# Attention and feed-forward on eight cores: order of the feed-forward chunks, place of the quantization, causal mask of the row maxima

**Profile.** How to read it: one execution, slowest core, us unless ns; L and a number is a source line. 1 busy time by engine, 2 the same in 40 slices (tenths; PEclk the granted TensorE clock), 3 DMA queues, 4 the chain that set the end, 5 groups by cost and what they waited for, 6 DMA issues and landing times.

```text
span 3654.8 us, 31088 instructions; the slowest of 8 cores (3627.0 to 3654.8 us)
## 1 busy us (share of the span) xinstructions
PE 3384.1 (93%) x9536; PEld 1505.2 (41%) x9536; DVE 1851.1 (51%) x2946; ACT 808.8 (22%) x1035; POOL 128.4 (4%) x237
## 2 busy tenths in 40 slices
PE   5679988998899988898799999999999999999999
PEld 3234344533334333333344444444444444444443
DVE  4778777866666466663324776673013520135200
ACT  1234244313333133334111111120001100011000
POOL 0010000000000000000000000000000000000000
PEclk9879999999999999999899999999999999999998
DMA  4203402330002310001332333334122341213331
GB/s 132 81 12 119 135 12 75 104 110 12 24 35 71 100 49 1 35 35 36 130 117 95 120 123 111 116 127 139 74 75 76 113 149 61 81 70 115 122 117 61
DMA packets 85186, 307.71 MB, mean 84 GB/s; under 512 B 10144, under 2 KB 10528, under 8 KB 79776
## 3 DMA queue, kind: packets, MB, share of 16 engines
q1 hardware_dynamic: 63392, 236.50, 18.8%
q10 hardware_dynamic: 14976, 46.14, 3.8%
q0 software_dynamic: 6656, 23.07, 1.8%
HBM read 245.91 MB, written 59.77 MB: 84 GB/s over the span
## 4 chain that ended last, share of the span: by engine, by line
PE 77%; DVE 11%; DVEq 5%; issue 3%; ACT 2%; DMA 1%; SPq 0%; ACTq 0%
PE ps L670 29%; PE ps L684 17%; PE ps L570 12%; PE ps L552 5%; PE ps L601 4%; PE ps L614 3%; DVE mem L1020 3%; PE ps L531 2%; PE ps L659 2%; DVEq L893 1%; PE ps L556 1%; DVEq L995 1%; DVE mem L926 1%; DVEq L1019 1%; DVE mem L917 1%
## 5 line engine op out<-in xcount | busy, mean ns | idle before, releaser
L670 PE MATMUL ps<-mem 128*128 128x512 f32 x2816 | 1212.3, 593 | 31.8 <-DMA mem<-wuq 31.3
L670 PEld LDWEIGHTS ps<-mem 128*128 128x128 f32 x2816 | 535.8, 190 | 707.7 <-issue 707.7
L684 PE MATMUL ps<-mem 128*128 128x512 f32 x1408 | 622.7, 606 | 0.0
L570 PE MATMUL ps<-mem 128*128 128x512 f32 (+3 forms) x1280 | 545.7, 572 | 14.9 <-ACT mem L746 14.5
L1020 DVE TENSOR_REDUCE mem<-ps 128x2 f32<-128x1024 f32 (+2 forms) x320 | 340.0, 1063 | 242.4 <-PE ps L531 231.0
L684 PEld LDWEIGHTS ps<-mem 128*128 128x128 f32 x1408 | 273.5, 194 | 348.5 <-issue 348.5
L840 ACT ACTIVATE mem<-ps 128x1024 f32<-128x1024 f32 (+1 forms) x320 | 285.9, 895 | 577.7 <-PE ps L570 328.4
L1121 DVE TENSOR_TENSOR mem<-mem,ps 128x512 f32<-128x512 f32 x88 | 60.4, 687 | 680.2 <-PE ps L670 637.0
L768 ACT ACTIVATE mem<-mem 128x1024 bf16<-128x1024 f32 (+2 forms) x156 | 139.0, 891 | 971.2 <-DVE mem L917 966.0
L570 PEld LDWEIGHTS ps<-mem 128*128 128x128 f32 x1280 | 240.2, 202 | 273.2 <-issue 261.6
L552 PE MATMUL ps<-mem 64*128 64x512 f32 (+3 forms) x1280 | 313.4, 569 | 7.1 <-DVE mem L1029 4.1
(11 more groups left out here) (75 smaller groups left out, 1925.9 us busy)
## 6 DMA issues: line engine op xcount, KB each, us to landing
mem<-wgq SPq DMA_DIRECT2D x88, 512.0 KB, 3.6
mem<-wuq SPq DMA_DIRECT2D x88, 512.0 KB, 4.5
mem<-wdq SPq DMA_DIRECT2D x32, 1408.0 KB, 6.6
mem<-wq ACTq DMA_DIRECT2D x32, 512.0 KB, 3.9
mem<-wo ACTq DMA_DIRECT2D x32, 512.0 KB, 4.1
mem<-wg SPq DMA_DIRECT2D x22, 512.0 KB, 3.5
mem<-wu SPq DMA_DIRECT2D x22, 512.0 KB, 3.3
wgq<-mem SPq DMA_DIRECT2D x22, 512.0 KB, 2.7
```

Of the source, the lines that this page charges most:

```text
L570: ins = pe.matmul(A_p[:, h, off:512], v_t[:, kt, p % 2, 64 * h:64 * h + 128], probs[g % 3][:, h, off:512], start=(s == 0), stop=(s == n_st ...
L670: ins = pe.matmul(S_p[gi % 2][:, w, :], GW[gi % 2][:, w, i, :], XB[c % 2][:, i, :], start=(i == 0), stop=(i == 7))
L684: ins = pe.matmul(o_bank(di), DW[di % 2][:, i, :], hq[c % 2][:, i, :], start=(i == 0), stop=(i == NHC - 1))
```

**Timings so far.**

| what | value |
|---|---|
| time, median of 3 runs | 3881.26 us (3641.24 to 4281.6) |
| the profiled execution: time, span of its slowest core | 3656.38 us, 3654.8 us |
| PE busy, DVE busy, ACT busy | 3384.1 us (93%), 1851.1 us (51%), 808.8 us (22%) |
| DVE busy from 150 to 450 us, from 450 to 700 us | 233.15 of 300 us, 190.02 of 250 us |
| PE busy from 1900 to 3400 us | all of it but 0.6 us |
| granted PE clock, 150 to 450 us; 1900 to 3400 us | 0.88; 1.00 |
| chain of waits, first 110 us: `DMA mem<-bo` (the last constant) | 8.86 us, from 13.73 us to 22.6 us |
| start of the feed-forward (L670's first product) | 1756.92 us, after 31.26 us of idle time |

**Reference program.**

```python
x = L0_attn_x                                  # (8, 2048, 1024)
xn = layernorm(x)
# s: causal attention on xn, 16 query heads, 4 key/value heads, head size 64;
#    layernorm of its result, then out @ Wo + bo
s = attn(xn)
# fp4: per block of 16 along the last axis, scale = max(max|v|/6, 1e-12),
#      v/scale rounded to {0,.5,1,1.5,2,3,4,6}, times scale
h = silu(fp4(xn) @ fp4(w_gate).T) * (fp4(xn) @ fp4(w_up).T)     # inner size 2816
g = silu(fp4(h) @ fp4(w_down).T)
y = x + s * g
```

**Change tried.** The feed-forward takes the chunks in the order 2, 3, 0, 1. Of the 44 gate and up slices, 32 are quantized in attention, as before, and 12 at the start of the feed-forward, where each step of the first two `G` now has one weight unit (12 of gate and up, 32 of the down weights). x of chunks 0 and 1 is stored unquantized, loaded again into its buffer during the feed-forward and quantized there in the first two `D`; x of chunks 2 and 3 is quantized in attention and stays where it is. In chunks 0 and 1 the mask of the row maxima is added by TensorE, as two 128-wide bf16 products for each head on top of the scores, and VectorE's addition is left out there. TensorE and VectorE no longer wait for the constants ahead of the first layernorm, and the last two stores of attention's weight units come behind the first loads of `GW`.

```diff
-PROJ_UNITS = (6, 8, 7, 5)
-ATTN_UNITS = (0, 4, 6, 8)
-FFN = (("G", 0), ("G", 1), ("D", 0), ("G", 2), ("D", 1), ("G", 3), ("D", 2), ("D", 3))
+PROJ_UNITS = (4, 6, 5, 6)
+ATTN_UNITS = (0, 0, 3, 8)
+NU = sum(PROJ_UNITS) + sum(ATTN_UNITS)
+FFN = (("G", 2), ("G", 3), ("D", 2), ("G", 0), ("D", 3), ("G", 1), ("D", 0), ("D", 1))
...
     QU += [("w", w0 + i) for i in range(PROJ_UNITS[c])]
-    QU += [("x", c, tq) for tq in range(4)]
+    if c >= 2:
+        QU += [("x", c, tq) for tq in range(4)]
...
+            if kind == "G":
+                if si < 2:
+                    here.append(("w", ku))
+                    ku += 1
+                if si == 1 and i < 8:
+                    here.append(("h", FFN[0][1]) + hu[8 + i][2:])
+                elif 8 <= i < 16:
+                    here += hu[spread(4, 8, i - 8) and (i - 8) // 2:][:spread(4, 8, i - 8)]
+                elif i >= 16:
+                    n = sum(spread(4, 6, k) for k in range(i - 16))
+                    here += hu[4 + n:4 + n + spread(4, 6, i - 16)]
+            elif si in (2, 4):
+                here += [("x", si // 2 - 1, i)] if i < 4 else hu[8 + 2 * (i - 4):10 + 2 * (i - 4)]
+            elif si == 6 and i < 4:
+                here += hu[8 + 2 * i:10 + 2 * i]
...
 def attn_ticks(c, i):
-    return spread(4 * (4 + ATTN_UNITS[c]), NP * n_steps(c), i)
+    return spread(4 * (ATTN_UNITS[c] + (4 if c >= 2 else 0)), NP * n_steps(c) // 2, i // 2) if i % 2 else 0
...  # sp_prog
-    load_xq(0)
-    load_xq(1)
...
+                    if gi in (1, 2):
+                        store_unit(NU - 3 + gi)
                     if gi >= 2:
                         sp.wait_ge(up_pe, gi - 1)
                     if gi == 1:
                         sp.wait_ge(av_pe, first_step(NC, 0))
...  # D
+                if c >= 2:
+                    load_xq(c - 2)
...  # pe_prog, score
-                                kb_t[r, p % 2, kc * 512:kc * 512 + w], start=True, stop=True,
+                                kb_t[r, p % 2, kc * 512:kc * 512 + w], start=True, stop=(kc < c or c >= 2),
                                 tile_position=(64 * h, 0))
+            if kc == c and c < 2:
+                for j in range(2):
+                    for h in range(2):
+                        r = slice(64 * h, 64 * h + 64)
+                        ins = pe.matmul(X_p[:, h, qt * 128:qt * 128 + 128], pm_t[r, 0, j, :], pm_t[r, 1, j, :],
+                                        start=False, stop=(j == 1), tile_position=(64 * h, 0))
...
-        pe.wait_ge(c_in, 9 * 16)
         pe.wait_ge(cs_v, 2)
         ln_stats(LN_X[0])
...  # G
-                pe.wait_ge(xq_in[c % 2], 16 * (c // 2 + 1))
+                pe.wait_ge(xq_v, 4 * (X_ORDER.index(c) + 1))
...  # dve_prog, row_max
-            if kc == c:
+            if kc == c and c >= 2:
                 d = X_p[:, :, qt * 128:qt * 128 + 128]
                 ve.tensor_tensor(d, d, tri_t.unsqueeze(1).broadcast_to([128, 2, 128]), ALU.add)
...
-        ve.wait_ge(c_in, 9 * 16)
-        ve.tensor_single_scalar(bq_t, bq_t, 0.125, ALU.mult)
         ve.drain().then_inc(cs_v, 1)
         ln_sums(LN_X[0], XB[0], ready_x(0))
```

More of the change, by code:

```diff
@@ L104, in build_nc @@
     blk_d = nc.inline_tensor(blk.reshape(128, 512), name="blk_c").ap()
+    half = np.arange(128)[:, None] % 64
+    em = [np.arange(128)[None, :] == half + 64 * j for j in range(2)]
+    bm_ = [np.arange(128)[None, :] > half + 64 * j for j in range(2)]
+    hi = np.concatenate([np.where(e, 0x3F80, 0) for e in em] + [np.where(b, 0xF149, 0) for b in bm_], axis=1)
+    hi = hi.astype(np.uint16)
+    pm_d = nc.inline_tensor(np.ascontiguousarray(hi).view(np.float32), name="pm_c").ap()
     cx = contextlib.ExitStack()
@@ L160, in build_nc @@
     eps = mem[:, 51346:51347]
+    pm_t = mem[:, 52500:52756].bitcast(BF16).rearrange("p (w j m) -> p w j m", w=2, j=2)
     hq = [mem[:, 8192 + i * 11264:8192 + (i + 1) * 11264].rearrange("p (i t) -> p i t", t=512) for i in range(2)]
@@ L208, in build_nc @@
     cs_v = sem("cs_v")
+    bq_v = sem("bq_v")
     x_v = sem("x_v")
@@ L257, in build_nc @@
             SI[kind, c, i] = len(SI)
-    G_NO = {c: i for i, c in enumerate(c for k, c in FFN if k == "G")}
+    G_ORDER = [c for kind, c in FFN if kind == "G"]
+    D_ORDER = [c for kind, c in FFN if kind == "D"]
+    G_NO = {c: i for i, c in enumerate(G_ORDER)}
     def d_stored(oc, slot):
-        n0 = len(GU_UNITS)
-        return sum(1 for k in range(n0, n0 + 4 * (oc + 1)) if k % 3 == slot)
+        return sum(1 for k in range(NU, len(GU_UNITS) + 4 * (oc + 1)) if k % 3 == slot)
     def o_bank(o):
@@ L276, in build_nc @@
     B_UNITS = {}
-    kw, hu = len(GU_UNITS), {c: [(g, tq) for g in range(4) for tq in range(4)] for c in range(NC)}
-    gi = 0
-    for kind, c in FFN:
+    ku = NU
+    for si, (kind, c) in enumerate(FFN):
+        hu = [("h", c if kind == "G" else FFN[si - 1][1], g, tq) for g in range(4) for tq in range(4)]
         for i in range(NHC if kind == "G" else 8):
@@ L282, in build_nc @@
             if kind == "G":
[L283 to L294, removed]
+                if si < 2:
[12 more added lines that the diff above has]
+                here += hu[8 + 2 * i:10 + 2 * i]
             B_UNITS[kind, c, i] = [(len(QU) + j, u) for j, u in enumerate(here)]
             QU += here
+    X_ORDER = [u[1] for u in QU if u[0] == "x" and u[2] == 0]
     def u_view(k):
@@ L345, in sp_prog @@
         for dst, src in ((ident, ident_d), (tri_t, tri_d), (blk_t, blk_d), (bq_t, bq_d), (bk_t, bk_d),
-                         (bv_t, bv_d), (g_t, g_d), (b_t, b_d), (bo_t, bo_d)):
+                         (bv_t, bv_d), (mem[:, 52500:52756], pm_d), (g_t, g_d), (b_t, b_d), (bo_t, bo_d)):
             sp.dma_start(out=dst, in_=src).then_inc(c_in, 16)
@@ L353, in sp_prog @@
         for c in range(NC):
+            if c + 2 < NC:
+                sp.wait_ge(nm_v, 4 * (LN_X[c] + 1))
+                sp.dma_start(out=xq_d[c, :, :, :], in_=XB[c % 2]).then_inc(xq_out[c % 2], 16)
             for _ in range(PROJ_UNITS[c]):
                 store_unit(k)
-                if k + 3 < len(GU_UNITS):
+                if k + 3 < NU:
                     load_unit(k + 3)
                 k += 1
-            sp.wait_ge(xq_v, 4 * (c + 1))
-            sp.dma_start(out=xq_d[c, :, :, :], in_=XB[c % 2]).then_inc(xq_out[c % 2], 16)
             if c + 2 < NC:
-                sp.wait_ge(xq_out[c % 2], 16 * (c // 2 + 1))
+                sp.wait_ge(pj_pe, PJ_NO["Q", c, 7] + 1)
+                sp.wait_ge(xq_out[c % 2], 16)
                 load_x(c + 2)
-            for _ in range(ATTN_UNITS[c]):
+            for _ in range(ATTN_UNITS[c] - (2 if c == NC - 1 else 0)):
                 store_unit(k)
-                if k + 3 < len(GU_UNITS):
+                if k + 3 < NU:
                     load_unit(k + 3)
@@ L370, in load_xq @@
         def load_xq(c):
-            sp.wait_ge(xq_out[c % 2], 32)
-            if c >= 2:
-                sp.wait_ge(up_pe, NHC * (c - 1))
+            sp.wait_ge(up_pe, NHC * (G_NO[c + 2] + 1))
             sp.dma_start(out=XB[c % 2], in_=xq_d[c, :, :, :]).then_inc(xq_in[c % 2], 16)
-        load_xq(0)
-        load_xq(1)
         sp.wait_ge(pj_pe, PJ_NO["V", NC - 1, 3] + 1)
@@ L388, in sp_prog @@
             if kind == "G":
-                if c >= 2:
-                    load_xq(c)
                 for hc in range(NHC):
+                    if gi in (1, 2):
+                        store_unit(NU - 3 + gi)
                     if gi >= 2:
@@ L396, in sp_prog @@
                     for w, src in enumerate((wgq, wuq)):
-                        if c == 0:
-                            k = 2 * hc + w
+                        k = 2 * hc + w
+                        if gi < NHC and k < NU:
                             sp.wait_ge(u_out[k % 3], 16 * (k // 3 + 1))
+                        elif gi < NHC:
+                            sp.wait_ge(ud_out[k % 3], 16 * ((k - NU) // 3 + 1))
                         sp.dma_start(out=GW[gi % 2][:, w, :, :], in_=src[hc, :, :, :]).then_inc(g_in[gi % 2], 16)
@@ L409, in sp_prog @@
                         sp.wait_ge(at_v, NP * NC)
-                    if c == 0:
+                    if di < 8:
                         for i in range(3):
@@ L455, in pool_prog @@
                                      base=0, channel_multiplier=-1).then_inc(mk_g, 1)
-        n0 = len(GU_UNITS)
+        n0 = NU
         def load_unit(k):
@@ L604, in pe_prog @@
             if c == 0:
+                pe.wait_ge(c_in, 10 * 16)
                 for p, s in todo:
@@ L662, in pe_prog @@
                     if gi >= 2:
-                        pc, ph = divmod(gi - 2, NHC)
+                        pc, ph = G_ORDER[(gi - 2) // NHC], (gi - 2) % NHC
                         pe.wait_ge(sc_v, SI["G", pc, ph] + 1)
@@ L678, in pe_prog @@
                     if di >= 2:
-                        pc, po = divmod(di - 2, 8)
+                        pc, po = D_ORDER[(di - 2) // 8], (di - 2) % 8
```

(23 more changed lines are left out.)

**Effect.** New time over old: 0.9821, so faster.

| what | before | after |
|---|---|---|
| median of six executions | 3706.23 us | 3733.93 us |
| undisturbed executions | 3641.24 to 3642.24 us | 3573.47 to 3580.53 us |
| after to before, undisturbed | 1 | 0.9821 (95%: 0.9807 to 0.9835) |
| the profiled execution: time, span of its slowest core | 3656.38, 3654.8 us | 3580.53, 3578.9 us |

The kernel became 1.8% faster, about 65 us.

The account below looks back on a forecast made before the run. TensorE was taken to bound the kernel, with only its idle time to be won; 30 + 60 - 15 + 10 + 8 = 93 us, from 3,656 to about 3,562 us, range 3,505 to 3,625 us.

Parts of the forecast that it names:

- the moved work lands where VectorE has room: First two G of the feed-forward: weight unit, product and half a hidden unit average under TensorE's 13.7 us step; no cost charged.
- the strongest to the other side: ScalarE-VectorE round trips delay VectorE 4 us in each of 44 feed-forward steps, 176 us, ending at 3,740 us; over 2% slower: 0.06.
- 60 us back from the 79.5 us: Chunks 0 and 1 of attention: fewer units and no mask additions on VectorE return 60 us of TensorE's waits.
- the mask products: Chunks 0 and 1: 256 added products cost TensorE some 0.07 us each, 18 us in all, 15 charged.
- Chunk 2: Chunk 2 of attention: five units fewer, worth perhaps 10 us.
- The feed-forward's first wait: Start of the feed-forward: TensorE's 31.3 us wait for gate and up slices shrinks by 30 us with first loads put ahead.
- The constants: Start of the kernel: constants no longer hold the first layernorm, perhaps 8 us won.

**Why the prediction came out as it did.**

The prediction was 93 us off 3,656, so about 3,562 us, a range of 3,505 to 3,625 us, and 0.60 on more than 2%. The changed kernel took 3573 to 3581 us, within the range, with a ratio of 0.9821, so the gain, 65 us, stayed just short of 2%.

**The main cause of the outcome.** The change wins in two places and gives back in a third. Chunk 0 of attention went from 243.7 to 196.3 us, since VectorE held TensorE there. The 31.3 us wait ahead of the feed-forward went. And the first two G of the feed-forward went from 665.6 to 717.3 us, 52 us more, since VectorE, with one weight unit in every step, came late with emptying the PSUM banks. With the twelve weight units back in attention the feed-forward took 1875.6 us instead of 1930.8 and had no such wait; with chunk 1 paced as before as well, the kernel took 3522 to 3525 us, ratio 0.968 (0.9638 to 0.9722).

**The step that failed** is "the moved work lands where VectorE has room", which set the price of the move at nothing; it was 52 us. The step held VectorE's own work (a weight unit, the product of gate and up, half a hidden unit) against the 13.7 us that TensorE takes for a step, on average. Its sum does not come out: with its own 9 us for a unit and 0.7 us for the product that is 14.2 us, which is not under 13.7 unless smaller units bring it down, and it does not work that out. The line that it cites as free of idle time is that of the down products, another stage; the line of gate and up beside it had 0.6 us of waiting for VectorE. Above all, a step on VectorE is longer than its work. From 1847 to 2354 us VectorE went through 33 steps of the changed kernel without a wait for TensorE, so its own pace set theirs (the stretch, VectorE's waits for ScalarE in it, and four starts of its product; L884 is silu, L797 the squares of the units):

```profile
1847.24:2353.59 506.35, 474.16 (x1077) 206.97 (x1076) 382.16 (x715) 101.93 (x143) 35.58 (x66) 0.98 0.39 130
...
DVE mem L1151 <- ACT mem L884: 50.9, 32, 1.8
DVE mem L956 <- ACT mem L797: 25.2, 22, 1.8
...
1880.30 0.69 DVE L1151 TENSOR_TENSOR mem<-mem,ps 128x512 f32<-128x512 f32 x1 [1.79 <-ACT mem L884]
...
1902.16 0.69 DVE L1151 TENSOR_TENSOR mem<-mem,ps 128x512 f32<-128x512 f32 x1 [1.79 <-ACT mem L884]
...
1913.58 0.69 DVE L1151 TENSOR_TENSOR mem<-mem,ps 128x512 f32<-128x512 f32 x1 [1.79 <-ACT mem L884]
...
1935.22 0.69 DVE L1151 TENSOR_TENSOR mem<-mem,ps 128x512 f32<-128x512 f32 x1 [1.79 <-ACT mem L884]
```

That is 15.3 us for a step: 11.6 us of work, 2.3 us of waiting for ScalarE (76.1 us in these 33 steps) and 1.5 us of short gaps between its own instructions. Over TensorE's 13.7 us it makes 1.6 us a step, 53 us in 33 steps, which is the loss. So the work alone, three quarters of the time, would have fitted on average, as the prediction said; with the round trips to ScalarE and the gaps it did not. No run took the round trips away, so this division rests on the trace.

The heavy steps alone do not explain it. A step with two full units takes VectorE 21.6 to 22.1 us (1880.30 to 1902.16, 1913.58 to 1935.22), 8 us more than TensorE's step, and the program lets TensorE be two steps ahead and no more. With the twelve units back in attention such steps are there too, but some steps beside them have no weight unit, VectorE catches up, and TensorE does not wait. In the changed kernel the step between has a weight unit of its own, takes 11.4 us and wins back only 2.3 of the 8 us.

The way that the prediction named as the strongest to the other side, round trips between ScalarE and VectorE making VectorE late in each of 44 steps for 176 us, named the place, the engine and a part of the mechanism rightly, at over three times the size. On TensorE the loss shows as nine waits for VectorE of 31.9 us in all, one at the output projection of 9.2 us, and for the rest as busy time at a lower clock.

**The second error was hidden by the sum.** The prediction took 60 us back from the 79.5 us that TensorE waited for VectorE in chunks 0 and 1, less 15 us for the mask products. The two chunks together gave 46.3 us, where 45 had been forecast, but that the two agree is luck. Of these waits 34 us came back (78.4 us in the two chunks before, 44.0 after); most of the rest came from TensorE's busy time, which the prediction held to be fixed but for the mask products, and which fell from 508.8 to 499.1 us although those add 19.0. And chunk 0 gave 47.5 us and chunk 1 nothing. In chunk 0 VectorE had 170 us of work within 244 us, and taking units and mask away shortened it. In chunk 1 TensorE is idle 27 to 29 us whether VectorE has 183 or 277 us of work, as long as units come at one quarter in every second step of attention: VectorE's load does not set those waits. So units leave chunk 1 for nothing. The wait's releaser does not say this, since it is the same line in both chunks. The waits one by one do. The list of waits of the kernel before for its chunk 0 (first line) and its chunk 1 gives total, times and longest wait in us:

```profile
PE ps L531 <- DVE mem L1020: 39.9, 18, 6.0
...
PE ps L531 <- DVE mem L1020: 11.1, 16, 1.6
```

About as many waits, but in chunk 0 some of several microseconds. Seven of 2.0 to 6.0 us, 24.7 us together, lie in the first 28 us of the chunk's attention (130 to 158 us); we read them as a backlog of VectorE.

**Where luck helped.** That the time came as near to the forecast as it did, 12 to 19 us off, owes something to terms that were put too low. Chunk 2 was put at 10 us and gave 19.4 us on this core; chunk 3 was put at nothing and gave 11.7 us. These 21 us more made up for a part of the 52 us that the feed-forward lost. Neither was tested by a run of its own.

**What was right.** The feed-forward's first wait: 30 us forecast, 31.3 us won, of which putting the stores behind the loads holds 16.0 us. The constants: 8 us forecast, 7.0 us won. The mask products: 18 us forecast, 19.0 us measured for 256 records. They pay only in chunk 0 (19.9 us won) and cost 1.3 us in chunk 1. The eight units of x that moved to the down products cost nothing that shows: with the twelve weight units back in attention and x still there, the feed-forward has no wait over 0.9 us.

**What to carry to other kernels.**

Before moving work off a busy engine, cut the profile into stages and look at the length of single waits: in the chunk where no wait for the row maxima at the scores passed 1.6 us a lighter load bought nothing, in the one with such waits of up to 6 us lighter work and the moved mask bought 47 us. These are two chunks of one kernel, so it is a hint and no rule. Before moving work to an engine with idle time, add up what a step takes there, its waits for other engines and the gaps between its instructions included, against the step of the engine that it feeds: here 11.6 us of work became 15.3 us, against 13.7. And leave light steps between heavy ones, as many as the buffers need. Spread side work evenly: sixteen units cost chunk 1 nothing with eight of them in its attention, at one quarter in every second step, and 26 us with ten of them there, where some steps took two.

**What the runs showed of the hardware.**

Here a wait of TensorE cost more than its length. In the feed-forward the waits of the changed kernel add up to 41 us, but the stage is 55 us longer than with the twelve units back in attention; the rest is busy time, 1884.6 against 1870.0 us for the same 4357 records, at a granted clock of 0.99 against 1.00. Blocks of 128 records behind a wait of 5 us took 57.4 instead of 55.1 us.

Chunk 0 shows the reverse. About the same 620 records were busy for 180.4 us before, at a mean clock of 0.81, and for 174.9 us at 0.86 with the units gone and the mask still on VectorE; with the mask products added, 749 records took only 168.0 us at 0.93. So the mask products came with a higher clock and less busy time; whether because they filled TensorE's gaps or because VectorE's missing addition made those gaps shorter, the runs do not tell apart. The Trainium skill (TensorE: Matmul & The Clock Gate, "What's actually happening") says that the clock stands at 1.2 GHz by default and that activity lifts it to 2.4 GHz; the mean clocks here, higher where there was less waiting, agree, as does the 0.54 in the 31.3 us in which TensorE idled ahead of the feed-forward.
